# Router and first LoRA factor as 36 columns of the feed-forward passes, and the condition's parameters in two packages

## The chip, the cores and the metric

The kernel runs on 8 cores of one Trainium2 chip. Each core takes 8 of the 64 batch elements, and the cores exchange nothing. The metric is the device time in microseconds of the slowest core.

## What is computed

Per batch element x is 32 channels by 512 positions. A condition network mixes eight 32x32 channel matrices, the mixed x goes through attention over the 32 channels, and a grouped convolution with a context bias feeds a linear layer with a gated LoRA. The last part is the one that the change rewrites; all arithmetic is float32.

```python
h = gelu(cond @ W0 + b0); h = gelu(h @ W1 + b1)
att = softmax(h @ W2 + b2)                              # 8 shares per batch element
mixed = einsum('boi,bih->boh', einsum('bk,koi->boi', att, weight), x) + att @ bias_k
x = x + attention(mixed)                                # 32 heads of 16, keys and values through a latent of 64
y = conv1d(x, cw, taps=9, groups=4) + cond @ c_weight + side
gates = softmax(y @ Wr)                                 # 4 experts
proj = y @ A                                            # 4 x 8 numbers per row
x = x + y @ W + b + sum_e 2 * gates[e] * (proj[e] @ Bm[e])
```

## The kernel before

A core's 8 batch elements are 256 rows of 512, held as two tiles `t` of 128 rows. Every engine runs a list of instructions that is written out by hand, in order, and waits on semaphores by name; nothing is reordered.

**The start.** SyncE issues all loads in one order (line 228 on): the condition's parameters (`condition_sb`, 282 columns), the mixing tables, the tokens `x_in` of both tiles, then the weights. TensorE first runs six matmuls on a constant (`keep_clock`, line 259), waits for `condition_in`, and computes the condition network: `w0` product (line 267), a seventh constant matmul, `w1` product (line 270), the second bias as one-row products for both tiles (line 274), the logits (line 277), the context (line 284), three more constant matmuls, and then waits for the channel mixing's weights (line 292). ScalarE does the two gelus (lines 857 and 859), VectorE the softmax and the mixing weights.

**The linear layer.** The convolution's output `conv[:, t]` is split into two parts that TensorE reads in its faster fp32r form: ScalarE copies it to `conv_hi` (`conv_high`, line 832), GpSimd subtracts to `conv_lo` (`conv_low`, line 951), one tile after the other. The weights `wf` (four row blocks `q` of 512 columns) are split in the same way, by ScalarE (line 868) and GpSimd (line 942). For each tile and each half `n` of 256 output columns, twelve passes add up in one PSUM bank: four high by high (line 464), four high by low (line 468), four low by high (line 473).

**Gates and LoRA.** `gates(t)` (line 455) multiplies the unsplit `conv` by `wg`, 36 columns in plain float32: 4 router logits and 32 numbers of LoRA's first factor, into a bank of its own. Then, per tile, on VectorE and ScalarE alternately: maximum (`gate_max`, line 685), exponential (`gate_exp`, line 841), reciprocal, scaling and product (`gate`, lines 689 to 694), rounding to `low_parts` (`low_high`, line 836), remainder (`low_rest`, line 700). TensorE turns the result (`lora_turn`, line 478), ScalarE copies it out of PSUM (`low_copy`, line 846), and `lora(t, n)` (line 486) adds the second factor and the bias to each half. VectorE adds the residual (line 713), and each half of each tile is stored.

TensorE's order after the convolution (lines 538 to 553):

```python
gates(0); feed_forward_high(0, 0); gates(1); feed_forward_high(0, 1)
feed_forward_low(0, 0); feed_forward_low(0, 1); lora_turn(0); lora_turn(1)
feed_forward_high(1, 0); lora(0, 0); lora(0, 1); feed_forward_low(1, 0); lora(1, 0)
feed_forward_high(1, 1); feed_forward_low(1, 1); lora(1, 1)
```

Of the kernel before, what the change touches and what calls it, by code (L numbers as in the profile page):

```python
# [10 lines left out]
P = 128  # L11
NB = P // C
T = B // NB
NP = 4
# [20 lines left out]
CONDITION = {"cond_t": B, "w0": COND, "b0": 1, "w1": COND, "b1": 1, "w2": KMIX, "b2": KMIX}  # L35
# [3 lines left out]
LATE = {"wconv": 3 * P, "wg": NP * GW}  # L39
# [13 lines left out]
def build(nc, condition, mixing, x_tok, latent_w, wk, wq, wv, tables, wo, late, wf, wlora, out):  # L53
# [10 lines left out]
    with ctx:  # L64

        condition_cols, condition_width = columns(CONDITION)
# [3 lines left out]
        late_cols, late_width = columns(LATE)  # L70
        condition_sb = sb("condition_sb", [P, condition_width])
# [5 lines left out]
        def cond(name):  # L77
            return condition_sb[:, condition_cols[name]]
# [9 lines left out]
        wg = late_sb[:, late_cols["wg"]].rearrange("m (q n) -> m q n", q=NP)  # L88
# [6 lines left out]
        wf_hi, wf_lo = sb("wf_hi", [P, NP, F], f32r), sb("wf_lo", [P, NP, F], f32r)  # L95
# [31 lines left out]
        wf_raw = sb("wf_raw", [P, NP, F])  # L127
# [36 lines left out]
        def ps_g(t): return bank(t, BB)[:, 0:GW]  # L164
# [3 lines left out]
        def ps_z(t, n): return bank(t, (A, CC)[n])[:, 0:F // 2]  # L168
# [6 lines left out]
        def ps_logit(t): return ps_logits(t)[:, 0:KMIX]  # L175

        condition_in, mixing_in, latent_in, tables_in = sem("condition_in"), sem("mixing_in"), sem("latent_in"), sem("tables_in")
# [32 lines left out]
        att_hi_ready, att_lo_ready, rows_dve, rows_act, conv_hi_ready, conv_lo_ready = (  # L210
            sem("att_hi_ready"), sem("att_lo_ready"), sem("rows_dve"), sem("rows_act"), sem("conv_hi_ready"),
            sem("conv_lo_ready"))
# [12 lines left out]
        @block.sync  # L225
        def _(sp):

            sp.dma_start(condition_sb[:, :], condition).then_inc(condition_in, 16)
            sp.dma_start(mixing_sb[:, :], mixing).then_inc(mixing_in, 16)
            for t in range(T):  # L230
                sp.dma_start(x_in[:, t, :], x_tok[:, t, :]).then_inc(x_in_loaded[t], 16)
            sp.dma_start(latent_sb[:, :], latent_w).then_inc(latent_in, 16)
            sp.dma_start(wk_sb[:, :], wk).then_inc(wk_in, 16)
            sp.dma_start(wq_sb[:, 0:NP // 2, :], wq[:, 0:NP // 2, :]).then_inc(wq_in[0], 16)
            sp.dma_start(tables_sb[:, :], tables).then_inc(tables_in, 16)
            sp.dma_start(wv_sb[:, :], wv).then_inc(wv_in, 16)
            sp.dma_start(wq_sb[:, NP // 2:NP, :], wq[:, NP // 2:NP, :]).then_inc(wq_in[1], 16)
            for n in range(2):
                sp.dma_start(wo_raw[n], wo[:, NC // 2 * n:NC // 2 * (n + 1), :]).then_inc(wo_in[n], 16)
            sp.dma_start(late_sb[:, :], late).then_inc(late_in, 16)  # L240
            sp.dma_start(wf_raw[:, :, :], wf).then_inc(wf_in, 16)
            sp.dma_start(wlora_raw[:, :], wlora).then_inc(wlora_in, 16)

            for t in range(T):
                sp.wait_ge(val_ready, t + 1)
                if t == 0:
                    sp.wait_ge(blocks_cleared, 1)
                for e in range(HH):
                    own = slice(C * e, C * e + C)
                    sp.dma_start(val_blk[own, t, :, e, :], val[own, t, :, :]).then_inc(val_spread[t], 16)  # L250

            for t in range(T):
                sp.wait_ge(out_ready, 2 * t + 1)
                sp.dma_start(out[t, :, half_columns(0)], out_sb[:, t, half_columns(0)]).then_inc(out_stored, 16)
            sp.wait_ge(out_stored, 2 * 16 * T)

        @block.tensor
        def _(pe):
# [5 lines left out]
            def condition_mlp():  # L264
                keep_clock(bank(0, A), 6)
# [6 lines left out]
                pe.wait_ge(ones_set, 1)  # L272
                for t in range(T):
                    pe.matmul(ps_logits(t), ones[0:1, :], repeated(cond("b2")[0:1, :], P // KMIX), start=True, stop=False)
# [177 lines left out]
            def gates(t):  # L452
                pe.wait_ge(conv_ready, t + 1)
                for q in range(NP):
                    mm = pe.matmul(ps_g(t), conv[:, t, q, :], wg[:, q, :], start=(q == 0), stop=(q == NP - 1))
                mm.then_inc(g_mm, 1)

            def feed_forward_high(t, n):
                pe.wait_ge(conv_hi_ready, t + 1)
                cols = half_columns(n)  # L460
                for q in range(NP):
                    if t == 0 and n == 0:
                        pe.wait_ge(wf_hi_ready, q + 1)
                    pe.matmul(ps_z(t, n), conv_hi[:, t, q, :], wf_hi[:, q, cols], start=(q == 0), stop=False)  # L464
                for q in range(NP):
                    if t == 0 and n == 0:
                        pe.wait_ge(wf_lo_ready, q + 1)
                    pe.matmul(ps_z(t, n), conv_hi[:, t, q, :], wf_lo[:, q, cols], start=False, stop=False)  # L468

            def feed_forward_low(t, n):  # L470
                pe.wait_ge(conv_lo_ready, t + 1)
                for q in range(NP):
                    pe.matmul(ps_z(t, n), conv_lo[:, t, q, :], wf_hi[:, q, half_columns(n)], start=False, stop=False)  # L473
# [7 lines left out]
            def lora(t, n):  # L481
# [4 lines left out]
                pe.matmul(ps_z(t, n), low_t[:, t, :], wlora_sb[:, half_columns(n)], start=False, stop=True).then_inc(z_mm, 1)  # L486
# [4 lines left out]
            keep_clock(bank(0, A), 3)  # L491
# [58 lines left out]
            lora(1, 0)  # L550
            feed_forward_high(1, 1)
# [4 lines left out]
        def _(dve):  # L556
# [125 lines left out]

            def gate_max(t):
# [94 lines left out]
        def _(act):  # L778
# [76 lines left out]
            act.wait_ge(condition_in, 16)  # L855
            act.wait_ge(mid1_mm, 1)
            act.activation(mid1[:, :], ps_mid1[:, 0:B], ACT.Gelu, bias=cond("b0")).then_inc(mid1_ready, 1)
            act.wait_ge(mid2_mm, 1)
# [56 lines left out]
            gate_exp(0)  # L915
            gate_exp(1)
            low_high(0)
# [7 lines left out]
        def _(pool):  # L925
# [23 lines left out]
            def conv_low(t):  # L949
                pool.wait_ge(conv_hi_ready, t + 1)  # L950
                pool.tensor_tensor(conv_lo[:, t, :, :], conv[:, t, :, :], conv_hi[:, t, :, :].bitcast(f32), ALU.subtract)\  # L951
                    .then_inc(conv_lo_ready, 1)
# [5 lines left out]
            pool.wait_ge(condition_in, 16)  # L958
# [20 lines left out]
            conv_low(1)  # L979
# [98 lines left out]
```

## Time and profile before

| | us |
|---|---|
| median of 3 runs | 62.3 (61.41 to 62.4) |
| the profiled execution | 60.63 |
| span of its slowest core, core 1 | 58.8 |
| spans of the other cores | 58.1 to 58.5 |
| outside the span | 1.83 |

The span runs from a core's first instruction to its last. All times of rows are counted from the start of that core's span. The profiled execution took less than the shortest of the three timed runs, so differences in microseconds are read from the profile, and the forecast is set against the median.

### The profile page before, as it was taken

Reading aid. Unit: us, or ns where it says so; the run is one execution under the profiler, and the core shown is the slowest. Engines: PE = TensorE matmul, PEld = TensorE weight load, DVE = VectorE, ACT = ScalarE, POOL = GpSimd, SP = SyncE. Lnnn points to the kernel's source line nnn. Section 1 sums busy time; section 2 is a strip of 40 time slices with the busy share of each in tenths; the row PEclk is TensorE's granted clock in tenths of the full one; section 3 lists DMA queues with packets and bytes.
Section 4 is the critical chain, followed back from the end, with each engine's and each line's share of the span. In section 5 each row is a group of like instructions: output and inputs, shape, how many; then the busy total and the mean of one; then the engine's idle time right before and its main releaser. Section 6 shows DMA issues by size and latency. Waiting matters only on the chain.

```text
span 58.8 us, 1558 instructions; the slowest of 8 cores (58.1 to 58.8 us)
## 1 busy us (share of the span) xinstructions
PE 52.9 (90%) x650; PEld 40.9 (70%) x650; DVE 30.8 (52%) x71; ACT 29.0 (49%) x64; POOL 27.3 (46%) x28
## 2 busy tenths in 40 slices
PE   4999958999999999995995999999999999999920
PEld 1335707997466667974773887785879999999900
DVE  2000478695996480899987438440613832452520
ACT  4503930455999997497247790940501405242000
POOL 6932019993599999439300008199400173500000
PEclk9999999999999999999999999999999999999999
DMA  0756799899989997202240000000000000000342
GB/s 0 209 85 190 273 201 237 214 307 373 384 212 274 314 261 141 73 11 52 59 85 0 11 0 0 6 11 0 0 0 0 0 11 0 0 0 0 116 152 89
DMA packets 3799, 6.39 MB, mean 109 GB/s; under 512 B 430, under 2 KB 2350, under 8 KB 3664
## 3 DMA queue, kind: packets, MB, share of 16 engines
q1 hardware_dynamic: 3504, 6.03, 37.6%
q10 hardware_dynamic: 288, 0.26, 1.3%
q8 instruction: 5, 0.08, 0.6%
q14 instruction: 2, 0.02, 0.2%
HBM read 5.21 MB, written 0.52 MB: 98 GB/s over the span
## 4 chain that ended last, share of the span: by engine, by line
PE 83%; DMA 5%; DVE 4%; ACT 3%; issue 1%; DVEq 0%
PE ps L447 9%; PE ps L378 6%; PE ps L317 6%; DMA condition_sb<-in_condition 5%; PE ps L400 4%; PE ps L387 4%; PE ps L364 4%; PE ps L426 4%; PE ps L415 4%; PE ps L292 3%; PE ps L464 3%; PE ps L355 3%; PE ps L311 3%; PE ps L473 3%; PE ps L468 3%; PE ps L421 3%
## 5 line engine op out<-in xcount | busy, mean ns | idle before, releaser
L942 POOL TENSOR_TENSOR wf_lo<-wf_raw,wf_hi 128x512 fp32r<-128x512 f32 x4 | 5.1, 1299 | 8.3 <-ACT wf_hi L868 8.3
L447 PE MATMUL ps<-late_sb,x_ph 128*128 128x128 f32 x48 | 5.8, 277 | 0.0
L447 PEld LDWEIGHTS ps<-late_sb,x_ph 128*128 128x128 f32 x48 | 5.5, 192 | 0.3 <-issue 0.2
L942 POOL TENSOR_TENSOR wq_lo<-wq_sb,wq_hi 128x512 fp32r<-128x512 f32 x4 | 5.0, 1270 | 1.7 <-ACT wq_hi L868 1.7
L951 POOL TENSOR_TENSOR conv_lo<-conv,conv_hi 128x512 fp32r<-128x512 f32 x2 | 2.5, 1270 | 6.5 <-ACT conv_hi L832 6.5
L262 PE MATMUL ps<-const-bfloat16-1.0 128*128 128x512 bf16 x10 | 4.2, 553 | 0.8 <-PEq L1070 0.8
L803 ACT ACTIVATE k_blk<-ps,mixing_sb 128x512 f32<-128x512 f32 x8 | 4.8, 684 | 0.0
L378 PE MATMUL ps<-k_blk,q_t 64*32 64x128 f32 x128 | 3.7, 271 | 0.7 <-ACT q_t L808 0.7
L317 PE MATMUL ps<-wq_sb,hid 128*128 128x512 f32 x8 | 3.8, 592 | 0.0
L378 PEld LDWEIGHTS ps<-k_blk,q_t 64*32 64x32 f32 x128 | 3.0, 106 | 1.1 <-ACT q_t L808 0.9
L967 POOL MEMSET val_blk<- 128x4352 f32 x1 | 3.7, 3720 | 0.0
L817 ACT ACTIVATE prob_t<-ps 128x512 f32<-128x512 f32 x4 | 2.3, 596 | 2.6 <-PE ps L387 2.6
L946 POOL TENSOR_TENSOR wo_lo<-wo_tail,wo_hi 128x512 fp32r<-128x512 f32 x2 | 2.5, 1274 | 1.8 <-ACT wo_hi L872 1.8
L292 PE MATMUL ps<-mix_blk,x_in 128*128 128x128 f32 x16 | 2.4, 281 | 0.9 <-DVE mix_blk L591 0.9
L400 PE MATMUL ps<-val_blk,prob_t 128*32 128x68 f32 x128 | 2.5, 223 | 0.7 <-ACT prob_t L817 0.7
L832 ACT ACTIVATE conv_hi<-conv 128x512 fp32r<-128x512 f32 x2 | 1.3, 631 | 3.8 <-DVE conv L678 3.8
L292 PEld LDWEIGHTS ps<-mix_blk,x_in 128*128 128x128 f32 x16 | 2.0, 191 | 1.4 <-DVE mix_blk L591 1.4
L624 DVE TENSOR_TENSOR q_rot<-ps,tables_sb 128x512 f32<-128x512 f32 x2 | 1.4, 692 | 3.0 <-PE ps L335 1.7
L713 DVE TENSOR_TENSOR q_rot<-ps,k_rot 128x256 f32<-128x256 f32 x4 | 1.6, 421 | 2.6 <-PE ps L486 2.6
L400 PEld LDWEIGHTS ps<-val_blk,prob_t 128*32 128x32 f32 x128 | 2.0, 108 | 1.3 <-ACT prob_t L817 1.1
L642 DVE TENSOR_REDUCE s_max<-ps 128x16 f32<-128x512 f32 x4 | 2.7, 686 | 0.3 <-PE ps L378 0.2
L646 DVE TENSOR_TENSOR prob<-ps,s_max 128x512 f32<-128x512 f32 x4 | 2.8, 691 | 0.1
(125 smaller groups left out, 125.7 us busy)
## 6 DMA issues: line engine op xcount, KB each, us to landing
wq_sb<-in_wq SPq DMA_DIRECT2D x2, 512.0 KB, 9.1
wf_raw<-in_wf SPq DMA_DIRECT2D x1, 1024.0 KB, 15.0
val_blk<-val SPq DMA_DIRECT2D x8, 68.0 KB, 4.1
x_in<-in_x_tok SPq DMA_DIRECT2D x2, 256.0 KB, 6.9
conv<-in_wo SPq DMA_DIRECT2D x1, 512.0 KB, 10.2
wo_tail<-in_wo SPq DMA_DIRECT2D x1, 512.0 KB, 12.4
late_sb<-in_late SPq DMA_DIRECT2D x1, 264.0 KB, 12.5
latent_sb<-in_latent_w SPq DMA_DIRECT2D x1, 256.0 KB, 7.1
```

Source lines behind the costliest of these rows:

```text
L262: pe.matmul(acc, busy[:, 0:P], busy, start=True, stop=True)
L292: mm = pe.matmul(ps_hid(t)[:, q * P:(q + 1) * P], x_in[:, t, q * M:(q + 1) * M], mix_blk[:, t, :, :].rearrange("r b o -> r (b o)"), start= ...
L317: mm = pe.matmul(ps_q(0), hid[:, 0, q, :], wq_sb[:, q, :], start=(q == 0), stop=(q == NP - 1))
L378: mm = pe.matmul(ps_scores(t, half)[tok, c * HH * C:(c + 1) * HH * C], q_t[rows, t, c, tok], k_blk[rows, t, :, c, tok], start=True, stop=True)
L400: mm = pe.matmul(ps_att(t, half)[tok, c * HH * DV:(c + 1) * HH * DV], prob_t[:, t, half, c, tok], val_blk[:, t, b, :, quad * DV:(quad + 1) ...
L447: mm = pe.matmul(ps_y(t)[:, b * P:(b + 1) * P], x1_ph[:, t, b, d:d + M], wconv[:, d, :], start=(d == 0), stop=(d == 2))
L642: dve.tensor_reduce(s_max[:, t, own(half)], score_rows(t, half), AX.X, ALU.max).then_inc(s_max_ready, 1)
L646: dve.tensor_tensor(prob[:, t, own(half), :], score_rows(t, half), s_max[:, t, own(half)].unsqueeze(2).to_broadcast([P, SLOTS, C]), ALU.su ...
L803: act.activation(k_blk[:, t, e, :, :].rearrange("p c n -> p (c n)"), ps_tk(t), ACT.Copy, scale=mixing_part("quarter")[:, e:e + 1]).then_in ...
L942: pool.tensor_tensor(lo[:, n, :], raw[:, n, :], hi[:, n, :].bitcast(f32), ALU.subtract).then_inc(lo_ready, 1)
L946: pool.tensor_tensor(wo_lo[:, c, :], wo_raw[c // 2][:, c % 2, :], wo_hi[:, c, :].bitcast(f32), ALU.subtract)\
L967: pool.memset(val_blk[:, :, :, :, :], 0.0).then_inc(blocks_cleared, 1)
```

## The change

Router and LoRA's first factor leave their own float32 products. Their 36 columns stand between the two halves of the outer weights (`wf` becomes 548 columns wide), so each of the twelve passes of half 0 has 292 columns, and the 36 numbers come out in the same bank behind half 0 when the low passes end. TensorE does half 0 of both tiles first, then half 1. `conv_low(1)` moves from GpSimd to VectorE, ahead of `gate_max(0)`; VectorE and ScalarE then finish tile 0's gate before tile 1's. `low_copy(0)` stays behind `low_high(1)` on ScalarE.

At the start, `condition_sb` is divided: `first_sb` (145 columns: transposed condition, `w0`, `b0`, `b2`) is loaded first, the rest (137 columns) next, everything else after it. One constant matmul gives way to the one-row product of the second bias for tile 0, and one of the three after the context goes.

```diff
+FIRST = {"cond_t": B, "w0": COND, "b0": 1, "b2": KMIX}
+CONDITION = {"w1": COND, "b1": 1, "w2": KMIX}
...
-LATE = {"wconv": 3 * P, "wg": NP * GW}
+LATE = {"wconv": 3 * P}
+FH = F // 2
+OUTER = {"half_0": FH, "gates": GW, "half_1": FH}
...
-        def ps_g(t): return bank(t, BB)[:, 0:GW]
+        def ps_g(t): return bank(t, A)[:, outer_cols["gates"]]
...
+        def outer_columns(n): return slice(0, FH + GW) if n == 0 else outer_cols["half_1"]
+        def ps_outer(t, n): return bank(t, (A, CC)[n])[:, 0:(FH + GW, FH)[n]]
...
+            sp.dma_start(first_sb[:, :], first).then_inc(first_in, 16)
             sp.dma_start(condition_sb[:, :], condition).then_inc(condition_in, 16)
...
                 keep_clock(bank(0, A), 6)
+                pe.wait_ge(first_in, 16)
+                pe.matmul(ps_mid1, cond("w0"), repeated(cond("cond_t"), PAD), start=True, stop=True).then_inc(mid1_mm, 1)
+                pe.wait_ge(ones_set, 1)
+                second_bias(0)
                 pe.wait_ge(condition_in, 16)
-                pe.matmul(ps_mid1, cond("w0"), repeated(cond("cond_t"), PAD), start=True, stop=True).then_inc(mid1_mm, 1)
-                keep_clock(bank(0, A), 1)
                 pe.wait_ge(mid1_ready, 1)
                 pe.matmul(ps_mid2, cond("w1"), repeated(mid1[:, :], PAD), start=True, stop=True).then_inc(mid2_mm, 1)
...
+                second_bias(1)
...
-            keep_clock(bank(0, A), 3)
+            keep_clock(bank(0, A), 2)
...
-            gates(0)
-            feed_forward_high(0, 0)
-            gates(1)
-            feed_forward_high(0, 1)
+            feed_forward_first(0, 0)
+            feed_forward_rest(0, 0)
             feed_forward_low(0, 0)
+            feed_forward_first(1, 0)
+            feed_forward_rest(1, 0)
+            feed_forward_low(1, 0)
+            feed_forward_first(0, 1)
+            feed_forward_rest(0, 1)
+            lora_turn(0)
             feed_forward_low(0, 1)
-            lora_turn(0)
-            lora_turn(1)
-            feed_forward_high(1, 0)
             lora(0, 0)
             lora(0, 1)
-            feed_forward_low(1, 0)
+            feed_forward_first(1, 1)
+            lora_turn(1)
+            feed_forward_rest(1, 1)
             lora(1, 0)
-            feed_forward_high(1, 1)
             feed_forward_low(1, 1)
             lora(1, 1)
...
             conv_add(1)
+            conv_low(1)
             gate_max(0)
+            gate(0)
+            low_rest(0)
             gate_max(1)
-            gate(0)
             gate(1)
-            low_rest(0)
             low_rest(1)
...
             gate_exp(0)
+            low_high(0)
             gate_exp(1)
-            low_high(0)
             low_high(1)
             low_copy(0)
             low_copy(1)
...
             conv_low(0)
-            conv_low(1)
```

## Rows read from the trace of the kernel before

**Rows 1.** The page: span of the slowest core, then the chain's shares.

```profile
span 58.8 us, 1558 instructions; the slowest of 8 cores (58.1 to 58.8 us)
...
PE 83%; DMA 5%; DVE 4%; ACT 3%; issue 1%; DVEq 0%
```

**Rows 2.** The chain that ended last, core 1: start us, us, what.

```profile
0.74 2.82 DMA condition_sb<-in_condition
...
9.03 0.71 PE ps L292 x4
...
20.30 0.94 PE ps L325 x4
...
48.01 0.82 PE ps L455 x8
...
51.22 0.47 PE ps L468 x4
...
52.63 0.30 PE ps L478 x2
...
53.88 0.24 PE ps L486 x2
...
56.23 0.42 DVE q_rot L713
```

**Rows 3.** Timeline, core 1, TensorE at the start: start us, us, engine, line.

```profile
0.78 2.72 PE L262 MATMUL ps<-const-bfloat16-1.0 128*128 128x512 bf16 x6 [0.78 <-PEq L1070]
...
3.60 0.50 PEld L267 LDWEIGHTS ps<-condition_sb 128*128 128x128 f32 x2 [1.01 <-DMA condition_sb<-in_condition]
```

**Rows 4.** Timeline, core 1, ScalarE in the tail (split, two splits, copies).

```profile
48.77 0.63 ACT L832 ACTIVATE conv_hi<-conv 128x512 fp32r<-128x512 f32 x1 [2.05 <-DVE conv L678]
...
51.46 0.26 ACT L836 ACTIVATE low_parts<-low 128x64 fp32r<-128x64 f32 x1 [0.21 <-DVE low L694]
52.02 0.26 ACT L836 ACTIVATE low_parts<-low 128x64 fp32r<-128x64 f32 x1 [0.30 <-DVE low L694]
52.78 0.47 ACT L846 ACTIVATE low_t<-ps 96x128 fp32r<-96x128 f32 x2 [0.50 <-PE ps L478]
```

**Rows 5.** Timeline, core 1, VectorE: one 128x512 split, then the tail.

```profile
12.51 0.68 DVE L611 TENSOR_TENSOR wk_lo<-wk_sb,wk_hi 128x512 fp32r<-128x512 f32 x1
...
50.70 0.16 DVE L685 TENSOR_REDUCE g_max<-ps 128x1 f32<-128x4 f32 x1 [1.68 <-PE ps L455]
...
51.79 0.19 DVE L694 TENSOR_TENSOR low<-ps,g_scaled 128x32 f32<-128x32 f32 x1
51.90 0.18 DVE L700 TENSOR_TENSOR low_parts<-low,low_parts 128x32 fp32r<-128x32 f32 x1
52.31 0.19 DVE L700 TENSOR_TENSOR low_parts<-low,low_parts 128x32 fp32r<-128x32 f32 x1 [0.23 <-ACT low_parts L836]
```

**Rows 6.** Timeline, core 1, GpSimd in the tail.

```profile
46.80 1.27 POOL L951 TENSOR_TENSOR conv_lo<-conv,conv_hi 128x512 fp32r<-128x512 f32 x1 [5.04 <-ACT conv_hi L832]
```

**Rows 7.** The page's costliest groups: GpSimd's split of the outer weights.

```profile
L942 POOL TENSOR_TENSOR wf_lo<-wf_raw,wf_hi 128x512 fp32r<-128x512 f32 x4 | 5.1, 1299 | 8.3 <-ACT wf_hi L868 8.3
```

**Rows 8.** Windows, core 1: last columns are granted clock, DMA share, GB/s.

```profile
2.00:3.00 1.00, 1.00 (x4) 0.30 (x2) 0.00 (x0) 0.23 (x2) 0.89 (x2) 1.00 0.97 280
```

**Rows 9.** DMA issues, core 1: KB each, median us to landing.

```profile
x_in<-in_x_tok SPq DMA_DIRECT2D x2, 256.0 KB, 6.9
...
mixing_sb<-in_mixing SPq DMA_DIRECT2D x1, 184.0 KB, 2.6
condition_sb<-in_condition SPq DMA_DIRECT2D x1, 141.0 KB, 2.8
```

**Rows 10.** Timeline, core 5, TensorE at the start.

```profile
3.29 0.73 PE L267 MATMUL ps<-condition_sb 128*128 128x128 f32 x2
...
8.35 0.71 PE L292 MATMUL ps<-mix_blk,x_in 128*128 128x128 f32 x4 [0.94 <-DVE mix_blk L591]
```

**Rows 11.** Timeline, core 1, SyncE: the issue of the tokens.

```profile
1.63 0.90 SPq L231 DMA_DIRECT2D x_in<-in_x_tok  x2
```

More of the change, by code:

```diff
@@ L50, in columns, with build @@
     return out, at
-def build(nc, condition, mixing, x_tok, latent_w, wk, wq, wv, tables, wo, late, wf, wlora, out):
+def build(nc, first, condition, mixing, x_tok, latent_w, wk, wq, wv, tables, wo, late, wf, wlora, out):
     f32, f32r = mybir.dt.float32, mybir.dt.float32r
@@ L64, in build @@
     with ctx:
+        first_cols, first_width = columns(FIRST)
         condition_cols, condition_width = columns(CONDITION)
@@ L70, in build @@
         late_cols, late_width = columns(LATE)
+        outer_cols, outer_width = columns(OUTER)
+        first_sb = sb("first_sb", [P, first_width])
         condition_sb = sb("condition_sb", [P, condition_width])
@@ L450, in convolve, with feed_forward_first @@
                     mm.then_inc(y_mm, 1)
[L452 to L458, printed above, removed]
+            def feed_forward_first(t, n):
                 pe.wait_ge(conv_hi_ready, t + 1)
-                cols = half_columns(n)
                 for q in range(NP):
@@ L463, in feed_forward_high, with feed_forward_rest @@
                         pe.wait_ge(wf_hi_ready, q + 1)
-                    pe.matmul(ps_z(t, n), conv_hi[:, t, q, :], wf_hi[:, q, cols], start=(q == 0), stop=False)
+                    pe.matmul(ps_outer(t, n), conv_hi[:, t, q, :], wf_hi[:, q, outer_columns(n)], start=(q == 0), stop=False)
+            def feed_forward_rest(t, n):
                 for q in range(NP):
@@ L467, in feed_forward_high @@
                         pe.wait_ge(wf_lo_ready, q + 1)
-                    pe.matmul(ps_z(t, n), conv_hi[:, t, q, :], wf_lo[:, q, cols], start=False, stop=False)
+                    pe.matmul(ps_outer(t, n), conv_hi[:, t, q, :], wf_lo[:, q, outer_columns(n)], start=False, stop=False)
             def feed_forward_low(t, n):
-                pe.wait_ge(conv_lo_ready, t + 1)
+                pe.wait_ge((conv_lo_pool, conv_lo_dve)[t], 1)
                 for q in range(NP):
-                    pe.matmul(ps_z(t, n), conv_lo[:, t, q, :], wf_hi[:, q, half_columns(n)], start=False, stop=False)
+                    mm = pe.matmul(ps_outer(t, n), conv_lo[:, t, q, :], wf_hi[:, q, outer_columns(n)], start=False,
+                                   stop=(n == 0 and q == NP - 1))
+                if n == 0:
+                    mm.then_inc(g_mm, 1)
             def lora_turn(t):
@@ L1041 @@
         "wconv": conv_blocks(a["L0_cond2_weight"]),
[L1042 removed]
     }
+    outer = by_phase(a["L0_ffn_W"].T)
+    gates = np.concatenate([a["L0_ffn_Wr"], a["L0_ffn_A"].reshape(ER, F)])
     def packed(names, own=None):
@@ L1049 @@
     shared = {
+        "condition": packed(CONDITION),
         "mixing": packed(MIXING), "latent_w": packed(LATENT), "tables": packed(TABLES),
@@ L1054 @@
         "late": packed(LATE),
-        "wf": phase_rows(by_phase(a["L0_ffn_W"].T)),
+        "wf": phase_rows(np.concatenate([outer[:, 0:FH], gates.T, outer[:, FH:F]], axis=1)),
         "wlora": by_phase(np.concatenate(
@@ L1058 @@
     }
-    order = ("condition", "mixing", "x_tok", "latent_w", "wk", "wq", "wv", "tables", "wo", "late", "wf", "wlora")
+    order = ("first", "condition", "mixing", "x_tok", "latent_w", "wk", "wq", "wv", "tables", "wo", "late", "wf", "wlora")
     def of_core(core):
@@ L1063, in of_core @@
         arrays = shared | {
-            "condition": packed(CONDITION, {"cond_t": a["cond_128"][mine].T}),
+            "first": packed(FIRST, {"cond_t": a["cond_128"][mine].T}),
             "x_tok": by_phase(a["x"][mine]).reshape(T, P, F).transpose(1, 0, 2),
```

36 lines of the change are left out of this document (21 added, 15 removed).

## The prediction

> **What bounds the kernel now.** I read the page's first line and the shares of its last chain first: TensorE holds 83% of it, loads 5%, VectorE and ScalarE 7% together [rows 1]. Then the chain piece by piece [rows 2]. It begins with the load of the condition's parameters (0.74 to 3.56 us), goes through the condition network on three engines until the channel mixing starts at 9.03, and from there is nearly all TensorE; the feed-forward begins at 48.01, its last product ends at 56.20, and the last residual starts at 56.23. So two stretches matter: the first 9 us, where a load and then dependent steps set the time, and the last 8 us, where TensorE never waits. Third comes the start on TensorE: six constant matmuls from 0.78, and a weight load that waits at 3.60 for the condition's package [rows 3]. Last the tail on ScalarE and VectorE [rows 4, 5], which before have time to spare, and that is the point to watch.
>
> **TensorE's own work.** The two gates cost 0.82 us each (eight instructions at 0.10 [rows 2], and a second group like it): -1.64. A pass of 256 columns costs 0.47/4 = 0.117 us, one of 512 columns 0.94/4 = 0.235 [rows 2], so cost goes by columns, and 292 columns should take 0.134. Half 0 has 24 such passes: 24 x 0.0165 = +0.40. The low bound is 0, if a pass of 256 columns is held by its weight load; that is unlikely, since the gates' instructions, with as large a weight load, take 0.10. I take +0.40. TensorE's work after the convolution falls from 8.19 to about 6.95 us. If nothing else came late, that were the gain: 1.24.
>
> **What the gates now wait for.** Before, the gates were the first thing after the convolution. Now the 36 numbers of tile 0 are complete only when its twelve passes have ended: 48.01 + 12 x 0.134 = 49.62, plus a little for the first pass, about 49.7. GpSimd's remainder for tile 0 is there at 46.80 + 1.27 = 48.07 [rows 6], in time for the third group of passes at 49.1. Tile 1's high part is ready at 48.77 + 0.63 = 49.40 [rows 4], in time for 49.7. VectorE, however, has been given tile 1's remainder ahead of the maximum: it waits for that 49.40, and a 128x512 split of this form takes it 0.68 [rows 5], so it runs from 49.43 to 50.11. TensorE does not suffer (it wants that remainder at 50.8), but the maximum of tile 0, queued behind it, starts at about 50.14 and not at 49.75.
>
> Now the chain that follows, with distances from tile 1's chain before, which ran without queueing. From its maximum at 50.70 to its remainder's start at 52.31 are 1.61 us; to its rounding at 52.02, 1.32 [rows 4, 5]. Tile 0 after the change: remainder starts at 50.14 + 1.61 = 51.75. The maximum of tile 1 follows on VectorE 0.11 to 0.19 later (51.79 to 51.90 is the distance of two such instructions, 0.18 the length of one [rows 5]): 51.90. Its rounding on ScalarE starts at 51.90 + 1.32 = 53.22.
>
> This decides the tail. ScalarE's list has the copy of tile 0's turned LoRA part behind the rounding of tile 1, and it keeps the list's order. TensorE turns tile 0 at 48.01 + 24 x 0.134 + 8 x 0.117 = 52.16, with the first pass's extra about 52.28; the parts are ready (51.75 + 0.19). The copy could then run at 52.43; it must wait until 53.22 + 0.21 (two short copies follow each other by 0.47 - 0.26 [rows 4]) = 53.43, and ends at 53.69. TensorE has done the turn (0.30/2 [rows 2]) and four low passes by 52.90 and then stands still until 53.72, a stall of 0.82. From there: two LoRA products 0.24, four passes 0.47, turn 0.15, four 0.47, LoRA 0.12, four 0.47, LoRA 0.12 [rows 2], 2.04 us. Starting anew after a wait costs between nothing and 0.24 (four products took 0.71 at 9.03 [rows 2], against 4 x 0.117); I take 0.1. The copy of tile 1 is done 0.41 after its turn starts, TensorE wants it after 0.62: no further wait. End: 53.72 + 0.1 + 2.04 = 55.86 against 56.20. **The tail gains 0.34 us**, with bounds of about 0.15 (the long restart) and 0.5. The chain over VectorE and ScalarE now sets the end, so it matters little whether the 36 columns cost 0.40 or nothing.
>
> On VectorE the row shows that the written order is kept: tile 0's remainder started at 51.90 before the change, behind tile 1's product at 51.79, though its input had been there since 51.46 + 0.26 = 51.72 [rows 4, 5]. The Trainium skill, TensorE: Matmul & The Clock Gate, section "Architectural detail: the array is 16× 32×32, not 1× 128×128", calls the queues of ScalarE and VectorE strict FIFO; by that rule the copy can't pass the rounding, and it speaks against most of this change's saving. By it the tail is -0.34; with a copy that could pass, it would be -1.15, the first rival below.
>
> **Wider weights.** ScalarE's and GpSimd's four splits each grow by 7%: 4 x 0.09 on GpSimd (1.299 each [rows 7]), 4 x 0.05 on ScalarE. GpSimd waits 5.04 us before its next work [rows 6], ScalarE 2.05 before the high part of tile 1 [rows 4]; what ended GpSimd's wait for these weights was ScalarE, not the load [rows 7]. Without that cover it would cost at most 0.4. Nothing on the path.
>
> **The start.** The package that TensorE waits for is halved, 141 KB to 72.5. While it moved, the DMA engines carried 280 GB/s [rows 8]; 68 KB less is 0.25 us at most. At the other end, size may not count at all: the mixing tables, 184 KB, took 2.6 us to land, the 141 KB of the condition 2.8 [rows 9]. And TensorE is busy with the six constant matmuls: on core 5, where the package landed earlier, the first product started at 3.29, on core 1 at 3.60 [rows 3, 10], so no more than 0.31 is to be had. Between 0 and 0.31 I take 0.15. The other half is issued one place later; it should land as the mixing tables did, at about 3.8, and is wanted no sooner than 4.5. Each later load is issued one issue, 0.45 us, later [rows 11]. The tightest is the tokens: issued at 1.63, landed 6.9 later at 8.5 [rows 9, 11], used at 9.03 [rows 2]. Delayed in full they land at 8.98, which would leave a gain of 0.05; with the range of a slower core, a loss of 0.05. The one-row product in place of the seventh constant matmul lies beside ScalarE's gelu, the removed matmul before the mixing beside a wait of 0.9 (so on core 5 [rows 10]): nothing, as long as the clock holds.
>
> **Sum.** -0.34 - 0.15 = -0.49 us. The profiled execution of 60.63 (58.8 span + 1.83 around it) would become 60.14; it lies below all three timed runs, so I take the difference off their median: 62.3 - 0.5 = **61.8**, with bounds of the terms at 61.5 and 62.2. A measurement of this kernel tells about 2% (1.25 us) from no change.
>
> **Rivals.**
> *First, no stall (0.12).* If the copy of tile 0 came before TensorE needed it, because the gate chain runs in less time than tile 1's rows or ScalarE passes a waiting instruction, LoRA of tile 0 starts at 52.90, turn 1 waits little, and the end is near 55.05: -1.15, with the start -1.3: 61.0. For it: TensorE's work does fall that much. Against: the chain needs 0.82 less.
> *Second, the start gives nothing (0.17).* The tokens, a load interval later, replace the condition as what ends last: -0.34 + 0.05 or so, 62.0.
> *Third, slower: the clock (0.06).* In the first microseconds six constant matmuls of 512 columns take 2.72 us, 0.45 each [rows 3], the 1.2 GHz level, though the granted clock's column reads 1.00 [rows 8]; later passes run at the 2.4 GHz level. Cores come up at different moments: core 5 mixes at 8.35, core 1 at 9.03 [rows 2, 10], more than the 0.31 of the load. With two constant matmuls fewer and one row in their place, the rise could come late. If the lower level lasted through the channel mixing, its sixteen products (0.71 per four [rows 2]) would take 2.8 us more: 64.6. It decides from about 9.9 us on, where the loss passes 1.7 and the total 2%. Against: the stretch from 0.78 to the first product is unchanged and longer than what is removed.
> *Fourth, 292 columns don't go by columns (0.05).* If such a pass cost what 512 columns do, the 24 would take 2.8 more; the stall is then gone, TensorE ends at about 57.2, +1.0: with the start 63.2.
>
> **Chances and range.** My forecast, -0.1 to -0.8, has 0.60. Faster by over 2% needs the first rival with a good start, or a lucky spread of the runs: 0.13. Slower by over 2%: the third, part of the fourth: 0.07. The rest, 0.80, is within 2%. The three runs before spread over 1.0 us, so the range takes the first rival's 61.0 with 0.2 of spread and the second's 62.0 with 0.5: 60.8 to 62.5.
>
> **What would show it.** Right: an idle time of 0.7 to 0.9 on TensorE before the LoRA products of tile 0 (line 486 before), ended by ScalarE's copy; that copy directly behind tile 1's rounding; passes of half 0 at 0.134; VectorE's split of 0.68 ahead of the first maximum; the first product 0.1 to 0.3 earlier. Wrong: no such idle time; tokens or the second package named as what TensorE or ScalarE waits for; products of twice the length after 6 us.

## The result, and the profile after

The changed kernel took 62.03 us in the median of 20 executions, the kernel before 62.48 us in 20 executions beside it. Executions in which one die's cores run visibly longer than the other's are left out of ratios; this leaves of the kernel before only executions in which no core reached 60 us, and of the changed one nearly all, so the ratio compares the change with before's best. That ratio is **1.0154, 95% interval 1.0115 to 1.0193**: slower, though by less than 2%, where 0.5 us less was forecast. The medians of all executions went the other way by 0.45, which is nearly the number forecast; the points below show that this doesn't confirm the sum of 0.49.

The profiled execution took 62.15 us; its slowest core, core 4, had a span of 60.4. Here is the span and the mean granted clock of three cores; the other five lie between 58.6 and 60.1. Before, all eight lay between 58.1 and 58.8 [rows 1].

```profile
core 0: 58.0 us, clock 1.000
core 1: 59.8 us, clock 1.000
...
core 4: 60.4 us, clock 0.943
```

The page of the changed kernel shows the slowest core. PEclk is the granted clock of TensorE in tenths, in 40 slices of 1.51 us.

```profile
span 60.4 us, 1525 instructions; the slowest of 8 cores (58.0 to 60.4 us)
...
PEclk9999955557999999999999999999999999999999
...
PE 71%; DVE 9%; ACT 6%; DMA 6%; issue 2%; SPq 1%; DVEq 0%; ACTq 0%
...
L964 POOL TENSOR_TENSOR wf_lo<-wf_raw,wf_hi 128x548 fp32r<-128x548 f32 x4 | 5.4, 1369 | 8.2 <-ACT wf_hi L890 8.2
```

On this core the granted clock reads half from the sixth slice to the ninth, 7.5 to 13.6 us. TensorE's share of the chain went from 83% to 71% [rows 1], VectorE's and ScalarE's from 7% together to 15%: the tail, which was TensorE's, is now theirs.

**The tail**, in the chain of core 0 (span 58.0): start, us, what.

```profile
47.39 0.02 issue
47.41 0.70 DVE conv L693
...
48.14 0.64 ACT conv_hi L853
...
48.81 0.69 DVE conv_lo L700
49.50 0.08 DVE g_max L705
...
51.16 0.08 DVE g_max L705
...
52.35 0.26 ACT low_parts L857
52.61 0.17 ACT low_t L867
...
52.91 0.53 PE ps L498 x2
...
54.50 0.28 PE ps L498
...
55.41 0.42 DVE q_rot L733
```

From the convolution's end on TensorE (47.39) to the start of the last residual (55.41) are 8.02 us; before, they were 8.22 (48.01 to 56.23 [rows 2]). The steps follow each other as forecast: `conv_low(1)` on VectorE for 0.69, then the maximum of tile 0, the maximum of tile 1, ScalarE's rounding of tile 1 and, directly behind it, the copy that TensorE waits for. TensorE's own rows on the same core:

```profile
47.75 0.69 PE L477 MATMUL ps<-wf_lo,conv_hi 128*128 128x292 f32 x4
48.28 0.70 PE L482 MATMUL ps<-wf_hi,conv_lo 128*128 128x292 f32 x4
48.83 0.81 PE L471 MATMUL ps<-wf_hi,conv_hi 128*128 128x292 f32 x4
...
52.91 0.53 PE L498 MATMUL ps<-wlora_sb,low_t 98*128 98x256 f32 x2 [0.68 <-ACT low_t L867]
```

Passes of 292 columns cost 0.53/4 = 0.13 (by the distance of two such groups, 47.75 to 48.28), and TensorE stands still for 0.68 before LoRA.

**The start.** TensorE on core 1, whose granted clock reads 1.00 throughout:

```profile
3.29 0.63 PE L282 MATMUL ps<-first_sb 128*128 128x128 f32 x2
3.85 0.79 PE L278 MATMUL ps<-first_sb,ones 1*128 1x128 f32 x2
4.58 0.80 PE L287 MATMUL ps<-mid,condition_sb 128*128 128x128 f32 x2
...
6.42 1.22 PE L291 MATMUL ps<-condition_sb,mid_rows 128*128 128x128 f32 x4 [0.33 <-DVE mid_rows L574]
...
9.25 1.22 PE L306 MATMUL ps<-mix_blk,x_in 128*128 128x128 f32 x4
...
12.44 0.61 PE L306 MATMUL ps<-mix_blk,x_in 128*128 128x128 f32 x4
```

The logits on the same core of the kernel before:

```profile
6.29 0.71 PE L277 MATMUL ps<-condition_sb,mid_rows 128*128 128x128 f32 x4
```

The first product starts at 3.29, 0.31 earlier than before [rows 3]. But the four products of the logits take 1.22 (0.71 before), and so do the channel mixing's four at 9.25 (0.71 at 9.03 before [rows 2]): the engine is still at the 1.2 GHz level, and stays there until about 12 us; only from 12.44 do four products of the mixing take 0.61. On core 4 it is another picture:

```profile
4.66 0.49 PE L287 MATMUL ps<-mid,condition_sb 128*128 128x128 f32 x2 [0.27 <-DMA condition_sb<-in_condition]
5.07 0.48 PE L278 MATMUL ps<-first_sb,ones 1*128 1x128 f32 x2
6.27 0.71 PE L291 MATMUL ps<-condition_sb,mid_rows 128*128 128x128 f32 x4 [0.71 <-DVE mid_rows L574]
...
8.80 1.22 PE L306 MATMUL ps<-mix_blk,x_in 128*128 128x128 f32 x4 [0.64 <-DVE mix_blk L606]
```

Here the logits take 0.71, so the clock was up by 6.27; and the mixing at 8.80 takes 1.22 again. Its windows (stretch, then busy time of five engines, granted clock, DMA share, GB/s) say when it fell and when it came back:

```profile
6.00:7.00 1.00, 0.73 (x5) 0.73 (x6) 0.38 (x2) 0.81 (x2) 0.47 (x2) 1.00 0.78 223
7.00:8.00 1.00, 1.00 (x4) 0.21 (x3) 0.71 (x4) 0.60 (x4) 0.29 (x1) 0.70 0.81 246
8.00:10.00 2.00, 1.36 (x6) 1.21 (x6) 1.83 (x7) 0.00 (x0) 1.34 (x3) 0.50 1.09 232
...
14.00:16.00 2.00, 2.00 (x16) 1.90 (x15) 1.12 (x3) 0.74 (x4) 0.00 (x0) 0.94 0.99 375
```

So there are two forms: a **late rise** (cores 1 and 2, spans 59.8 and 59.9), which the granted clock's column doesn't show, and a **fall** after an early rise (cores 4, 5, 7), which it does. Cores 3 and 6 (58.6 and 58.8) rise late too: their logits also take 1.22, and the higher level comes there during the channel mixing, by about 10 us. Only core 0 (58.0) ran the whole start at the higher level once it had risen; before, all eight cores did so from the logits on (0.71). The loads behind the start, as the median to landing on core 4:

```profile
mixing_sb<-in_mixing SPq DMA_DIRECT2D x1, 184.0 KB, 3.7
...
first_sb<-in_first SPq DMA_DIRECT2D x1, 72.5 KB, 1.9
condition_sb<-in_condition SPq DMA_DIRECT2D x1, 68.5 KB, 3.4
```

The first package lands in 1.9 instead of 2.8 (core 1 before [rows 9]), the second only in 3.4, the mixing tables in 3.7 instead of 2.6. This differs by core: over all eight the first lands in 1.9 to 2.6, where the undivided one took 2.5 to 2.9, the second in 1.9 to 3.8, and the tables in 3.2 to 4.4 (before 2.6 to 3.3). On core 4 the `w1` product waits 0.27 for the second package (above), on core 5 0.58, on core 7 0.79.

### The profile page after: what moved, and what is told of

It reads as the page before. It is cut to its first block, busy times and chain, and to the rows that moved or that the text cites. A ratio compares the mean times of both kernels' runs of the same rounds, so it can differ in the third digit from the quotient of the medians.

```text
span 60.4 us, 1525 instructions; the slowest of 8 cores (58.0 to 60.4 us)
## 1 busy us (share of the span) xinstructions
PE 53.3 (88%) x632; PEld 42.1 (70%) x632; DVE 32.0 (53%) x72; ACT 29.2 (48%) x64; POOL 26.4 (44%) x27
## 4 chain that ended last, share of the span: by engine, by line
PE 71%; DVE 9%; ACT 6%; DMA 6%; issue 2%; SPq 1%; DVEq 0%; ACTq 0%
PE ps L461 9%; PE ps L306 6%; PE ps L392 6%; PE ps L331 6%; DMA condition_sb<-in_condition 6%; PE ps L414 4%; PE ps L325 4%; PE ps L401 4%; PE ps L378 4%; PE ps L440 3%; PE ps L429 3%; PE ps L369 3%; PE ps L435 3%; PE ps L421 2%; PE ps L344 2%
## 5 line engine op out<-in xcount | busy, mean ns | idle before, releaser
L964 POOL TENSOR_TENSOR wf_lo<-wf_raw,wf_hi 128x548 fp32r<-128x548 f32 x4 | 5.4, 1369 | 8.2 <-ACT wf_hi L890 8.2
L306 PE MATMUL ps<-mix_blk,x_in 128*128 128x128 f32 x16 | 4.2, 431 | 0.6 <-DVE mix_blk L606 0.6
L306 PEld LDWEIGHTS ps<-mix_blk,x_in 128*128 128x128 f32 x16 | 3.7, 330 | 1.4 <-DVE mix_blk L606 1.4
L274 PE MATMUL ps<-const-bfloat16-1.0 128*128 128x512 bf16 x8 | 3.6, 606 | 0.8 <-PEq L1094 0.8
L973 POOL TENSOR_TENSOR conv_lo<-conv,conv_hi 128x512 fp32r<-128x512 f32 x1 | 1.3, 1271 | 4.7 <-ACT conv_hi L853 4.7
L574 DVE COPY mid_rows<-mid 128x256 f32<-128x256 f32 x1 | 0.7, 673 | 4.4 <-ACT mid L881 4.4
L471 PE MATMUL ps<-wf_hi,conv_hi 128*128 128x292 f32 (+1 forms) x16 | 2.9, 301 | 0.0
```

The source lines that it names most:

```text
L274: pe.matmul(acc, busy[:, 0:P], busy, start=True, stop=True)
L306: mm = pe.matmul(ps_hid(t)[:, q * P:(q + 1) * P], x_in[:, t, q * M:(q + 1) * M], mix_blk[:, t, :, :].rearrange("r b o -> r (b o)"), start= ...
L471: pe.matmul(ps_outer(t, n), conv_hi[:, t, q, :], wf_hi[:, q, outer_columns(n)], start=(q == 0), stop=False)
L964: pool.tensor_tensor(lo[:, n, :], raw[:, n, :], hi[:, n, :].bitcast(f32), ALU.subtract).then_inc(lo_ready, 1)
```

## Experiments

One profile can't count late cores, so the table takes the spans of all cores in all executions of a kernel: the share of core spans under 59 us, from 59 to under 60, and from 60 up, and the share of core records with a granted clock under 0.98. A kernel's time is that of its slowest of eight cores. A late core is here one with a span of 59 us or more; those of 60 us or more set the time of an execution.

| kernel | executions | under 59 | 59 to 60 | 60 and up | clock under 0.98 | median us |
|---|---|---|---|---|---|---|
| before, all with spans on record | 47 | 61% | 19% | 20% | 1% | 62.4 |
| changed | 20 | 46% | 38% | 16% | 14% | 62.03 |
| constants back | 6 | 75% | 8% | 17% | 15% | 61.98 |
| start only | 6 | 44% | 31% | 25% | 29% | 62.64 |
| tail only | 6 | 67% | 6% | 27% | 0% | 62.13 |
| copy early | 9 | 69% | 28% | 3% | 18% | 61.58 |
| full rows | 12 | 82% | 14% | 4% | 16% | 61.25 |
| no late constants | 7 | 2% | 23% | 75% | 39% | 63.56 |
| filled | 6 | 100% | 0% | 0% | 0% | 60.55 |
| filled, one package | 7 | 100% | 0% | 0% | 0% | 60.48 |
| before, full rows | 6 | 81% | 19% | 0% | 0% | 60.89 |
| filled, late copy | 6 | 67% | 27% | 6% | 10% | 61.35 |

A span holds the tail as well as the start, and the tail is 0.2 shorter in the changed kernel and 0.94 shorter with the early copy (below). So shares show the start only between kernels with one tail: copy early and changed have the same start, and their shares differ by the tail.

The kernel before already has late cores: 39% of its spans, and 20% at 60 us or more. If cores were independent, an execution without one of these 20% would have a chance of about 0.8^8 = 17%; 9 of the 47 (19%) were such. None of the 47 had all eight cores under 59 us, as the profile had from which the prediction was worked out, and none was as fast (60.86 at best, against 60.63).

**The kernel before, again**, with no edit.

> The kernel before, unchanged, for the spans and clocks of all its cores in many executions. Clock theory (the time of an execution is set by whichever core's TensorE comes up late or falls back to 1.2 GHz in the first 12 us): a ratio of 1.00, and core spans that lie in groups, many at 58.1 to 58.8 us, some at 59.5 to 60.6, with at least one late core in most executions, since the runs so far lie mostly at 62.2 to 62.7. Tail theory (what the change made slower is its gate chain): no such groups, all cores of all executions within 58 to 59.

62.09 us, ratio 1.0084 (0.9923 to 1.0244): no difference that six executions can show. Five of the six had a core of 60 us or more, as the clock theory expected; the tail theory, which had all cores within 58 to 59, is out. In its profile core 0 is a late core (59.4 us):

```profile
3.78 0.79 PE L267 MATMUL ps<-condition_sb 128*128 128x128 f32 x2 [0.29 <-DMA condition_sb<-in_condition]
4.37 0.63 PE L262 MATMUL ps<-const-bfloat16-1.0 128*128 128x512 bf16 x1
...
5.72 1.22 PE L274 MATMUL ps<-condition_sb,ones 1*128 1x128 f32 x4
...
9.95 0.61 PE L292 MATMUL ps<-mix_blk,x_in 128*128 128x128 f32 x4
```

Compared with core 1 of the first profile [rows 2, 3], the first product starts 0.18 later, the channel mixing 0.92 later. Nearly all that lies between is at the 1.2 GHz level: the one-row bias products take 1.22 for four (0.71 on most of the other cores).

**Constants back.** The theory tried here is that the removed constant matmuls let the clock come up late or fall.

```diff
                 second_bias(0)
+                keep_clock(bank(0, A), 1)
...
-            keep_clock(bank(0, A), 2)
+            keep_clock(bank(0, A), 3)
```

> The changed kernel with the two constant matmuls put back, one behind the one-row product of tile 0 and the third after the context. Clock theory: fewer late cores than in the changed kernel, no granted clock of 0.5 after 6 us, a median 0.3 to 0.8 us below the changed kernel's 62.0, that is 61.2 to 61.7. Tail theory and load theory (tokens and tables come one issue later): no difference from the changed kernel, 61.9 to 62.2.

61.98 us, ratio 1.0052 (0.9855 to 1.0248). The time missed the 61.2 to 61.7 that was expected. The share under 59 us rose from 46% to 75%, but that of 60 and up (17%) and the lowered clock (15% of core records) stayed as they were: two constants at these places took away some of the milder late rises and none of the falls. The theory holds in part at most.

**Start only and tail only.** Each takes one half of the change: the divided package with its start put on the kernel before; the 292-column passes and the new tail with before's start.

```diff
-CONDITION = {"cond_t": B, "w0": COND, "b0": 1, "w1": COND, "b1": 1, "w2": KMIX, "b2": KMIX}
+FIRST = {"cond_t": B, "w0": COND, "b0": 1, "b2": KMIX}
+CONDITION = {"w1": COND, "b1": 1, "w2": KMIX}
```

> The kernel before with the divided package and the changed constant matmuls alone; gates and tail as before. Clock theory: core spans in the changed kernel's groups (58 to 60.7 us), granted clock of 0.5 on some cores, a median of 62.2 to 62.6. Tail theory: no loss, 62.0 to 62.3, no late cores. Load theory: the wait before the channel mixing ends with the tokens, slower by 0.3.

> The changed kernel with the start of the kernel before; only gates and tail are changed. Clock theory: from the end of the convolution to the last residual's start 8.0 us against 8.2 before, with a TensorE wait of 0.7 ended by ScalarE's copy; a median 0.2 below the kernel before, about 62.3, and its groups of core spans. Tail theory: slower than before by 0.5 us or more.

Start only: 62.64 us, just above the 62.2 to 62.6 expected, ratio 1.0057 (0.9887 to 1.0228), 29% of records with a lowered clock. Tail only: 62.13 us, ratio 0.9898 (0.9664 to 1.0132), no record with a lowered clock, where the kernel before has 1%. Its tail takes 8.04 us on core 7 (47.61 to 55.65), as expected, so the theory that the tail makes the kernel slower by 0.5 us is out. The falls belong to the new start and to nothing in the tail; of the late rises of before, tail only keeps its share. The times alone don't part the two, as either has a core of 60 us or more in four of six executions.

**Copy early.** The theory on the tail is that the wait of 0.68 comes of the order of ScalarE's list alone.

```diff
             gate_exp(1)
-            low_high(1)
             low_copy(0)
+            low_high(1)
```

> The changed kernel with one line moved: ScalarE's copy of tile 0's turned LoRA part stands ahead of the rounding of tile 1. Theory that the tail is set by the order of ScalarE's list: the wait of 0.68 us before LoRA's products of tile 0 goes, from the end of the convolution to the last residual's start 7.2 to 7.3 us against 8.0, core spans 0.7 lower in each group. Rival (the tail is set by the gate chain, whatever the order): the wait stays, 8.0 us.

The chain of core 0:

```profile
48.16 0.54 PE ps L471 x4
...
53.01 0.47 PE ps L498 x2
...
55.44 0.42 DVE q_rot L733
```

From the convolution's end (48.16) to the last residual are 7.28 us instead of 8.02 from the same point, as expected, and no wait stands before LoRA. The Trainium skill, TensorE: Matmul & The Clock Gate, section "Architectural detail: the array is 16× 32×32, not 1× 128×128", has ScalarE as strict FIFO; the two kernels agree, with 0.74 us between them. The whole took 61.58 us (before 62.40 beside it), ratio 1.0044 (0.9984 to 1.0104): with the tail 0.94 shorter than before, still no gain over before's best, as the start holds the loss.

**Full rows.** The theory is that the one-row products of the second bias, with 1 row of 128 in use, do less for the clock than full ones. Here the bias is added by a product over all 128 rows, each with 1/128 of it.

```diff
-    pe.matmul(ps_logits(t), ones[0:1, :], repeated(cond("b2")[0:1, :], P // KMIX), start=True, stop=False)
+    pe.matmul(ps_logits(t), row_share[:, :], repeated(cond("b2"), P // KMIX), start=True, stop=False)
...
+            dve.memset(row_share[:, :], 1.0 / P).then_inc(row_share_set, 1)
```

> The changed kernel with the second bias as products over all 128 rows (a matrix of 1/128 against the tiled bias) in place of one row; as many instructions of the same length, at the same places, and the same loads. Clock theory with rows (a one-row product doesn't hold the clock up): fewer cores with a granted clock below 0.98 (14% of the changed kernel's) and fewer late cores. Clock theory with waits alone (the loads that come later leave gaps): the same shares as in the changed kernel, 46% under 59 us, 14% with the clock lowered.

61.25 us, ratio 0.995 (0.9883 to 1.0017). The share under 59 us rose from 46% to 82% and that of 60 and up fell from 16% to 4%; the lowered clock stayed (16%), so the expectation was met for the late cores and missed for the falls. This takes away late rises and leaves falls: the two forms don't answer to the same edits. The products are not of the same length, as had been expected: at the lower level a pair takes 0.63 (core 0, at 3.72) and not 0.79, at the upper 0.39 and not 0.48. A part of what late cores win is thus shorter work and not the clock.

**No late constants.** This goes the other way, with the changed kernel without the two constants ahead of the channel mixing.

```diff
             context()
-            keep_clock(bank(0, A), 2)
             channel_mix(0, range(0, 2))
```

> The changed kernel without the two constant matmuls behind the context, so without anything on TensorE there until the mixing. Clock theory: more cores late or with a lowered clock than the changed kernel's 54% and 14%, a median of 62.3 or more. If these constants don't matter: the same shares.

63.56 us, ratio 1.0223 (1.0174 to 1.0273): slower, as expected; 75% of cores at 60 us or more, and 39% of records with a lowered clock. The median of seven holds three executions of 67 to 69 us; the three fastest, 62.55 to 62.78, lie 0.7 above the changed kernel's median, and the median core span is 60.3 against 59.2. Two constant matmuls less at this place, 1.06 us of work on core 1 of the changed kernel (from 8.28), thus cost 0.7 to 1.1 us.

**Filled.** The changed kernel with the early copy, full rows, and constants in the waits of the start behind the second package: one behind `second_bias(1)`, two ahead of the context, three behind it.

```diff
                 second_bias(1)
+                keep_clock(bank(0, A), 1)
...
-            context()
             keep_clock(bank(0, A), 2)
+            context()
+            keep_clock(bank(0, A), 3)
```

> The changed kernel with the early copy, the second bias over all rows, and constant matmuls in the waits: one behind the second bias of tile 1, two ahead of the context, three behind it. Clock theory: TensorE is at 2.4 GHz by 7.6 us on every core, no core falls back, spans of 57.3 to 59, a median of 60.3 to 60.9. If the late rise has another cause, the late cores stay, now at 59.3 to 60, and the median is 61.3 or above.

60.55 us (60.31 to 60.75) against 62.40, **ratio 0.9875 (0.9811 to 0.9939)**; every core under 59 us, none with a lowered clock. Core 7 at the start:

```profile
5.23 0.38 PE L275 MATMUL ps<-const-bfloat16-1.0 128*128 128x512 bf16 x1
5.92 0.71 PE L293 MATMUL ps<-condition_sb,mid_rows 128*128 128x128 f32 x4 [0.31 <-DVE mid_rows L577]
...
7.33 0.81 PE L275 MATMUL ps<-const-bfloat16-1.0 128*128 128x512 bf16 x3
8.65 0.71 PE L308 MATMUL ps<-mix_blk,x_in 128*128 128x128 f32 x4 [0.50 <-DVE mix_blk L609]
```

The logits and the mixing take 0.71 for four: the 2.4 GHz level, held over the wait of 0.50. But this level was expected by 7.6 us on every core, and that missed: cores 2 and 4 still run the logits at 1.22 and rise only between 9 and 10.5 us. Core 2, the slowest at 58.9:

```profile
5.30 0.79 PE L288 MATMUL ps<-mid,condition_sb 128*128 128x128 f32 x2 [0.95 <-DMA condition_sb<-in_condition]
...
6.89 1.22 PE L293 MATMUL ps<-condition_sb,mid_rows 128*128 128x128 f32 x4
...
10.52 0.60 PE L308 MATMUL ps<-mix_blk,x_in 128*128 128x128 f32 x4
```

It waits 0.95 for the second package, which on this core landed in 4.1, and no constant stands in this wait. So late rises remain, only milder ones; that every core is under 59 us also owes 0.74 to the early copy.

**Filled, one package.** The same with the condition's parameters in one package again.

> The previous version with filled waits and early copy, with the condition's parameters in one package again; TensorE's list is the same. Clock theory, with the divided package worth little: no late cores, a median within 0.2 of that version's 60.55. If the divided package is worth the 0.15 us that the prediction gave it or more: 60.7 to 60.9. If its second half and the later loads cost more than the first half gains: 60.2 to 60.4.

60.48 us (59.87 to 60.56) against 62.46 beside it; the median core span 57.5 against 57.7 with two packages. As expected, the 0.31 by which the first product can start earlier comes to nothing here. This is the fastest version run; no ratio is on record for it.

**Before, full rows.** The one edit of the second bias, in the kernel before, and nothing of the change.

> The kernel before with the second bias over all 128 rows in place of one row, nothing else. Clock theory with rows: its late cores (39% at 59 us or more) become fewer than 20%, the median falls from 62.4 to 61.0 to 61.7. Clock theory without rows (only gaps count): 39% late cores, 62.4.

60.89 us (60.59 to 61.19) against 62.46 beside it, by medians -2.5% and a little under the 61.0 to 61.7 expected; of 48 core spans none reached 60 us, against 20% before, and 19% are late, against 39%. Core 0:

```profile
5.67 1.06 PE L275 MATMUL ps<-condition_sb,row_share 128*128 128x128 f32 x4
6.57 1.22 PE L278 MATMUL ps<-condition_sb,mid_rows 128*128 128x128 f32 x4
...
9.44 0.67 PE L293 MATMUL ps<-mix_blk,x_in 128*128 128x128 f32 x4
```

This core is not early (59.1 us, logits at 1.22), but its mixing starts at 9.44 and not at 9.95 as on the late core of before. Much of this is not the clock: from the `w1` product to the logits are 1.48 us (5.09 to 6.57), where the late core of before took 1.87 (5.00 to 6.87) at the same level: four full-row products take 1.06 there, four one-row products 1.22, and they also start and end sooner behind `w1`. At the upper level there is nothing of this (1.17 on core 3 here and on core 5 of the first profile). The 0.39 doesn't explain the whole: before's spans of 60.0 to 61.1 less 0.39 would be 59.6 to 60.7, and the longest here is 59.4. So the latest rises are gone, as the clock theory with rows had it. No ratio is on record.

**Filled, late copy.** The filled start with ScalarE's list as in the change, to see whether both gains add up.

> The changed kernel with filled waits and the bias over all rows at the start, its tail as changed, with the late copy. It differs from the changed kernel in instructions on TensorE before 9 us alone. Clock theory: no late cores, no lowered clock, 60.55 + 0.73 = 61.2 to 61.3 against the changed kernel's 62.0. Tail theory: 62.0.

61.35 us against 62.46: by the medians both gains add up, nearly as expected (60.55 + 0.74 = 61.29). But no late core and no lowered clock were expected, and 33% of the spans are late and 10% of the records lowered. With the early copy the same spans would be 0.74 shorter, and most of them under 59 us. The profiled execution, 62.41 us, has a core of 60.6 us at a granted clock of 1.00, core 5:

```profile
4.21 0.80 PE L283 MATMUL ps<-first_sb 128*128 128x128 f32 x2 [0.71 <-DMA first_sb<-in_first]
...
7.26 1.23 PE L293 MATMUL ps<-condition_sb,mid_rows 128*128 128x128 f32 x4
```

The first package came late (3.42 us from issue to landing), TensorE waited 0.71 for it and started at 4.21, and the lower level lasted until about the mixing, at 11.27. So the filled start, too, has a late core where a load is late. An execution of 67.06 us stays unexplained.

## Why the prediction was wrong

**The step that failed** is the last sentence on the start: the one-row product in place of a constant matmul, and the removed matmul before the mixing, cost "nothing, as long as the clock holds". It didn't hold. The cost of that step: the median core span of the changed kernel is 59.2 against 58.7, though its tail is 0.2 shorter, so the start lost 0.7 on the median core, where a gain of 0.15 was written down. It is shown by experiments: start only has the lowered clock and tail only doesn't; without the last constants nearly all cores are late; and with the same tail and the same loads as the changed kernel the median core span is 58.8 with the constants back and 58.5 with full rows, so these two edits give back 0.4 and 0.7 of the 0.7, a part of it by shorter products. Full rows also take the kernel before from 58.7 to 58.4, so some 0.3 of the loss lies elsewhere. The falls answer to neither edit. With the waits filled and the early copy none was seen in 13 executions; with the late copy one core read 0.971, and four cores of the execution of 67.06 us read 0.84 to 0.94.

**The metric** makes this more than an average. The slowest of eight cores counts. Before, 9 of 47 executions had no core at 60 us, with a slowest core of 59.1 to 59.7; of the changed kernel's 20 there are 4, with 59.6 to 59.9. So the best executions became slower by some 0.4. Over all executions the mean span of the slowest core was 60.41 before and 60.35 after, the median 60.60 and 60.20: a core that is late anyway has the shorter tail and, it may be, the earlier first product as a gain, which is argued and not shown. The medians' 0.45 is thus no proof of the sum of 0.49; that it lies near the forecast is luck. The clue stood in the table before the prediction: the profiled execution lay 1.7 us under the median of the runs. It was read as an offset to be taken off; it was in the main the price of a late core.

**Third rival**: the mechanism was named, with the right place, and given 0.06. Its price was too high, 2.8 us for a whole channel mixing at the lower level: on core 4 that did happen, and from the mixing's start to the latent's first product are 4.43 us (8.80 to 13.23) against 2.61 on core 0 (8.46 to 11.07), 1.8 more. The latest cores of this profile lose 1.0 to 1.6 us of span (59.8 to 60.4 against before's 58.8). That the kernel before had the same trouble in a fifth of its cores wasn't seen, and would have raised the chance. The argument against was that the stretch from 0.78 to the first product is unchanged; its six matmuls are, but the level is seen to change later, from 3.3 us on (core 5, whose `w0` products at 3.29 take 0.45 and not 0.63) to about 12 (core 1).

**The tail's mechanism was right** in its order: conv_low(1) ahead of the maximum, the list's order on ScalarE, the copy directly behind tile 1's rounding, TensorE idle in front of LoRA. Its size was off: -0.20 (8.02 against 8.22) instead of -0.34. The wait was 0.68, not 0.82, and LoRA's start 5.52 after the convolution's end instead of 5.71. But from there to the last product it took 2.48 instead of 0.1 + 2.04 us (52.91 to 55.39): the pair of LoRA products 0.53 instead of 0.24 + 0.1, and the LoRA product of tile 1's first half 0.28 instead of 0.12. There ScalarE's copy of tile 1 ended 0.58 after its turn began, not 0.41, and TensorE wanted it after about 0.5, not 0.62. "No further wait" was that term. The first rival, a copy in time, came about in copy early: 0.94 off the tail where 1.15 was estimated.

**The start's other terms.** The first product came at 3.29 on every core but core 2 (3.38), on core 1 0.31 earlier, the upper bound. "It should land as the mixing tables did, at about 3.8" failed on at least three cores: on 4, 5 and 7 TensorE waited 0.27 to 0.79 for the second package, and `w1` began at 4.66 to 4.98 instead of the 4.5 from which it was wanted. The second package as what TensorE waits for, and products of twice the length after 6 us, were two of the prediction's own signs of being wrong, and both came (1.22 for 0.71, taken roughly as twice). The tokens weren't waited for, so the second rival's own mechanism didn't occur, though its result did (a start that gives nothing): with filled waits one package did as well as two. Passes of 292 columns at 0.13 (0.134 estimated), conv_low(1) at 0.69 (0.68), and the splits' 7% more (1369 against 1299 ns on GpSimd [rows 7]), hidden, were right; the fourth rival is out.

**What stays open** is why the clock falls on one core and only rises late on its neighbour under the same program, and how much of the filled version's gain belongs to each of its constants, which were added together. What the divided load adds is open too: in the changed kernel's profile the three cores that fell are the three that waited for the second package, but core 6 of constants back fell without that wait, and no run has the changed kernel's list on TensorE with one package.

## What to carry to other kernels

Where a profile is faster than the median of the runs, look at the spans of all cores in all runs before working from it: the time of the slowest of eight is set by the chance of one late core. Count a dependent stretch on TensorE, with short waits and few-row products, as work that the clock depends on: what is removed there is not free, and full-row or constant products in its place gained 1.0 us (filled against copy early, 61.58 to 60.55) to 1.6 us (before with full rows) of the median here. When shares of long spans are compared between versions, see first that the rest of the span is the same. When an engine's list is in a fixed order, see what the moved consumer stands behind; one line moved on ScalarE was worth 0.74 us.

## What the runs showed of the hardware

With products that use one row of 128 the clock's latest rises came more often than with full-row ones: in the kernel before, this edit alone took the cores of 60 us or more from 20% to none of 48, and 1.6 us off the median. The falls of the changed kernel stayed (14% of records with one row, 16% with full rows). The one-row products were also the longer ones: four in a row took 1.22 us at the lower level and 0.71 at the upper, four full-row ones 1.06 and 0.61.

The granted clock's column reads 1.00 on cores where four products take 1.22 us instead of 0.71; it shows a fall (0.50) but not a rise that hasn't come. Lengths of equal instructions are the better witness.

The Trainium skill, TensorE: Matmul & The Clock Gate, section "Part 1: The HAM clock gate (the "warmup" mystery)", says that the clock is throttled by default, that activity lifts it, and that the moment differs between runs of one kernel. The traces agree: core 0 of the kernel before runs the logits in 0.71 us in its first profile and in 1.22 in the second. On the eight cores of the changed kernel's profile the 2.4 GHz level comes anywhere from 3.3 us (core 5) to about 12 us (core 1). The Trainium skill puts the cost at under 1% of a typical span. Here the measurement decides otherwise: the one edit that took the latest rises from the kernel before was worth 1.6 of 62.5 us, 2.5%, a small part of it by shorter products.
